# A Mamba-2 layer with two feed-forward parts: the first norm of batch 1 on ScalarE and GpSimd, dt in thirds, and other orders around the scan

**Trace summary.** How to read it: one execution, slowest core, us unless ns; L and a number is a source line. 1 busy time by engine, 2 the same in 40 slices (tenths; PEclk the granted TensorE clock), 3 DMA queues, 4 the chain that set the end, 5 groups by cost and what they waited for, 6 DMA issues and landing times.

```text
span 489.5 us, 6236 instructions
## 1 busy us (share of the span) xinstructions
PE 472.6 (97%) x2112; PEld 377.4 (77%) x2112; DVE 312.1 (64%) x534; ACT 236.5 (48%) x444; POOL 206.7 (42%) x236
## 2 busy tenths in 40 slices
PE   7998999999999899999999899999999999999995
PEld 7876777776777678888788778888888888888884
DVE  3793676745787766677988989866948523411233
ACT  5887767776567765645233344224815530032300
POOL 6834464525662687676787000010014342133321
PEclk9999999999999999999999999999999999999999
DMA  8532021012213324442333066411300000200001
GB/s 247 206 109 68 20 86 66 21 44 105 89 46 126 109 77 160 153 171 98 110 116 116 16 239 212 147 46 37 98 16 1 0 1 12 75 1 0 2 17 68
DMA packets 14431, 40.80 MB, mean 83 GB/s; under 512 B 2368, under 2 KB 2368, under 8 KB 14400
## 3 DMA queue, kind: packets, MB, share of 16 engines
q1 hardware_dynamic: 14400, 40.41, 24.2%
HBM read 38.30 MB, written 2.10 MB: 83 GB/s over the span
## 4 chain that ended last, share of the span: by engine, by line
PE 83%; DVE 9%; issue 3%; ACT 3%; POOL 2%; POOLq 0%; DVEq 0%
PE psA L1622 8%; PE psA L1623 8%; PE psA L1409 6%; PE psA L1411 6%; PE psB L1632 4%; PE psB L1631 4%; PE psA L1415 3%; PE psA L1417 3%; PE psA L1597 3%; PE psA L1601 3%; PE psA L1600 3%; DVE xbc L1164 3%; PE psB L1597 3%; PE psB L1600 2%; PE psB L1601 2%
## 5 line engine op out<-in xcount | busy, mean ns | idle before, releaser
L1622 PE MATMUL psA<-xT_h,q_gu 128*128 128x512 f32 x176 | 70.1, 398 | 0.0
L1623 PE MATMUL psA<-xT_l,q_gu 128*128 128x512 f32 x176 | 69.1, 392 | 0.0
L667 POOL TENSOR_SCALAR var<-mv 128x1 f32<-128x1 f32 x16 | 4.9, 304 | 128.7 <-DVE mv L1056 128.6
L1027 ACT ACTIVATE gate_t<-psA 128x512 f32<-128x512 f32 x22 | 13.1, 597 | 75.1 <-PE psA L1623 75.1
L1361 DVE TENSOR_TENSOR prod_t<-gate_t,psA 128x512 f32<-128x512 f32 x22 | 15.1, 688 | 51.7 <-PE psA L1623 48.6
L812 POOL TENSOR_TENSOR int_l<-prod_t,int_h 128x512 fp32r<-128x512 f32 x22 | 28.7, 1304 | 45.7 <-ACT int_h L1032 45.7
L729 POOL TENSOR_TENSOR beta<-wsum,beta 128x512 fp32r<-128x512 f32 x28 | 36.0, 1309 | 24.8 <-ACT beta L888 24.8
L1622 PEld LDWEIGHTS psA<-xT_h,q_gu 128*128 128x128 f32 x176 | 33.1, 188 | 8.2
L1623 PEld LDWEIGHTS psA<-xT_l,q_gu 128*128 128x128 f32 x176 | 33.1, 188 | 7.4
L1632 PE MATMUL psB<-q_dn,int_l 128*128 128x512 f32 x88 | 34.3, 389 | 0.0
L1631 PE MATMUL psB<-q_dn,int_h 128*128 128x512 f32 x88 | 34.2, 389 | 0.0
(11 more groups left out here) (253 smaller groups left out, 1348.0 us busy)
## 6 DMA issues: line engine op xcount, KB each, us to landing
raw<-in_f_gu_t SPq DMA_DIRECT2D x22, 512.0 KB, 3.4
raw<-in_w_gu_t SPq DMA_DIRECT2D x14, 512.0 KB, 4.1
raw<-in_f_dn_t SPq DMA_DIRECT2D x10, 512.0 KB, 3.5
raw<-in_w_gu_t SPq DMA_DIRECT2D x14, 256.0 KB, 2.6
raw<-in_w_dn_t SPq DMA_DIRECT2D x7, 512.0 KB, 3.4
raw<-in_w_in_t SPq DMA_DIRECT2D x5, 512.0 KB, 4.0
x<-in_hidden SPq DMA_DIRECT2D x8, 256.0 KB, 4.7
out<-x SPq DMA_DIRECT2D x8, 256.0 KB, 2.0
```

The lines of the kernel that those rows point to most:

```text
L1622: nc.tensor.matmul(ps, w, seq(xT_h, k, b), start=k == 0, stop=False)
L1623: done = nc.tensor.matmul(ps, w, seq(xT_l, k, b), start=False, stop=k == KD - 1)
```

**Starting point.**

| what | value |
|---|---|
| time, median of 3 | 493.44 us |
| profiled execution: its time / its span | 491.24 us / 489.5 us |
| TensorE busy | 472.6 us, 97% |
| VectorE, ScalarE, GpSimd busy | 312.1, 236.5, 206.7 us |
| mean granted clock of TensorE | 0.998 of full speed |
| 36 to 48 us: TensorE, VectorE busy | 10.23, 4.87 us |
| 150 to 170 us: TensorE busy | 18.60 us of 20 |
| 170 to 200 us: TensorE busy | 28.72 us of 30 |
| 240 to 280 us: TensorE, VectorE busy | 38.47, 35.88 us of 40 |
| 280 to 320 us: TensorE, VectorE busy | 38.79, 36.08 us of 40 |
| 440 to 489.5 us: TensorE busy | 43.63 us of 49.5 |

**Task.**

```python
def rmsnorm(x, w):
    return x * jax.lax.rsqrt(jnp.mean(x * x, axis=-1, keepdims=True) + EPS) * w

h = rmsnorm(x, ln1_w)
h = x + mamba2(h, ...)        # w_in, causal conv of 4 taps, silu, dt, scan in chunks of 128, gate, w_out
h2 = rmsnorm(h, ln2_w)
mlp = silu(h2 @ gate_w.T) * (h2 @ up_w.T) @ down_w.T       # 1792 wide
x = layernorm(x + h + mlp)
gate, up = bitlinear(x, w_gate), bitlinear(x, w_up)        # weights rounded to -1, 0, 1; 1376 wide
x = layernorm(x + bitlinear(gate * up, w_down))
# within mamba2:
zxbcdt = x @ w_in.T
dt = jax.nn.softplus(dt + dt_bias)
a = dt * -jnp.exp(A_log)
```

**Modification.** The mean squares, scales and turns of batch 1's four tiles come later in the list, and the scaling, which was one instruction on VectorE, is now one on ScalarE (times the reciprocal deviation) and one on GpSimd (times the weight). The dt of a batch is split in three steps, which for batch 0 come behind j = 0, 1 and 2, not behind j = 5. The residual sum on GpSimd waits for VectorE's scaled tile. At the end of the scan and in the loop several steps are put in another order or split.

```diff
-    steps += [("norm1", 4), ("norm1", 5), ("dt", 0), load("in", 1), ("norm1", 6), ("norm1", 7)]
-    steps.append(load("in", 2))
+    steps += [("dt", 0), load("in", 1), load("in", 2)]
...
+        if j < 3:
+            steps.append((("dtturn", "dtlog", "dtend")[j], 0))
+        if j in (0, 1):
+            steps += [("norm1", NC + 2 * j), ("norm1", NC + 2 * j + 1)]
...
+        if 1 <= j <= NC:
+            steps.append(("scale1", NC + j - 1))
-        if j == 6:
+        if j == 5:
             steps.append(("until", 0, 0))
-        if 1 <= j <= NC:
-            steps.append(("turn1", NC + j - 1))
+        if NC <= j < 2 * NC:
+            steps.append(("turn1", j))
...
         steps += after + [("conv", 0, j)] + last
-        if j == 5:
-            steps.append(("dtturn", 0))
...
-        if s == NX + NZ - 1:
-            steps += before + first + after + [("thigh", NC - 1), ("tlow", NC - 1)] + second + [("gsplit", 0)]
+        if s == NX + NZ - 2:
+            steps += before + first + after + second + [load("ga", s + 2)] + last
+        elif s == NX + NZ - 1:
+            steps += before + first + after + second + [("thigh", NC - 1), ("gsplit", 0, 0)]
...
-    steps += [("p1", NPRE - 1), ("p2", NPRE - 2), load("gb", 1), ("p2", NPRE - 1)]
+    steps += [("p1", NPRE - 1), ("trest", NC - 1), ("tlow", NC - 1), ("a22", 0), ("gsplit", 0, 1),
+              ("p2", NPRE - 2), load("gb", 1), ("a22", 1), ("p2", NPRE - 1)]
...
-            steps.append(("gsplit", f + 1))
+            steps += [("gsplit", f + 1, 0), ("gsplit", f + 1, 1)]
+        steps.append(("p5", f))
         if f + 2 < FM:
-            steps.append(load("gb", f + 2))
+            steps += [load("gb", f + 2), ("a22", f + 2)]
-        if f == FM - 1:
-            steps.append(load("dn", 0))
...
-        steps.append(("p5", f))
...
+        if f == FM - 2:
+            steps.append(load("dn", 0))
...
-        if f in (8, 10, 12):
+        if f in (8, 10):
             loads_now, halves = ternary()
             steps += loads_now
-        if f >= 8:
+        if 8 <= f < 12:
             steps.append(halves.pop(0))
-    steps += [("p4", FM - 1), load("dn", 1), ("m1", FM - 1)]
+    steps += [("m1", FM - 1), ("p4", FM - 1), load("dn", 1)]

     for f in range(FM):
+        steps.append(("act", 0, f + 2) if f + 2 < FM else ("act", 1, f + 2 - FM))
         if f % 2 == 0 and f // 2 + 2 < FM // 2:
             steps.append(load("dn", f // 2 + 2))
-        steps.append(("act", 0, f + 2) if f + 2 < FM else ("act", 1, f + 2 - FM))
...
-            if tern and f in (2, 4):
+            if tern and f in (0, 2, 4):
...
                 elif kind == "outproj":                                    # GpSimd
                     ...
                     reciprocal_deviation(step, sq[:, i:i + 1], 1.0 / D)
-                    pool.wait_ge(*freed_b(step))
+                elif kind == "xsum":
+                    t = tile_of(step)
+                    pool.wait_ge(nrm_ready, NC + t + 1)
                     nc.gpsimd.tensor_tensor(x[:, t, :], x[:, t, :], nrm[:, t % 2, :], ALU.add).then_inc(u_ready, 1)
...
+                elif kind == "scale1":                                     # GpSimd
+                    pool.wait_ge(scaled, t - NC + 1)
+                    nc.gpsimd.tensor_tensor(xn[:, t, :], xn[:, t, :], ln1_sb[:], ALU.mult).then_inc(scaled_nrm, 1)
...
+                elif kind == "scale1":                                     # ScalarE
+                    s.wait_ge(rstd_ready, i + 1)
+                    nc.scalar.activation(xn[:, t, :], x[:, t, :], ACT.Copy, scale=rstd[:, i:i + 1]).then_inc(scaled, 1)
```

More of the change, by code:

```diff
@@ L68, in scan_parts @@
                 decay.append(("until", b, r + 1))
+            if r >= 2:
+                decay.append(("xsum", b, r - 2))
             leave = [("outproj", b, r - 1)] if 1 <= r <= NC else []
@@ L95, in build_schedule @@
         if j == NX + NZ - 1:
-            steps.append(("dtturn", 1))
+            steps += [("dtturn", 1), ("dtlog", 1)]
         steps += after + [("conv", 0, j)] + last
-        if j == 5:
-            steps.append(("dtturn", 0))
     sums = [("sumgu", f) for f in range(FF)] + [("sumdn", p) for p in range(FF // 2 + 1)]
@@ L109, in build_schedule @@
         steps += before + ([("conv", 1, j - 1)] if convolve else []) + [("inproj", 1, j)] + after
+        if j == 0:
+            steps.append(("dtend", 1))
         steps += ([("conv", 1, j)] if convolve else []) + last
@@ L114, in build_schedule @@
             steps.append(load(*sums.pop(0)))
-        if j >= NX + NZ - 2:
-            steps.append(load("ga", j - (NX + NZ - 2)))
+        if j == NX + NZ - 1:
+            steps += [load("ga", 0), load("ga", 1)]
         if j == NX:
@@ L133, in build_schedule @@
         elif turned and s < NX + NZ - 3:
-            steps += before + first + [("turn2", 1, *turned), ("thigh", *turned)] + second
+            steps += before + first + [("turn2", 1, *turned), ("thigh", *turned), ("trest", *turned)] + second
             steps += [step for step in after if step[0] != "turn2"] + [("tlow", *turned)] + last
@@ L140, in build_schedule @@
                 if step[0] == "turn2":
-                    steps.append(("thigh", step[2]))
+                    steps += [("thigh", step[2]), ("trest", step[2])]
             steps += second + [("tlow", c) for c in turned] + last
-        if s + 2 < NPRE:
+        if s + 2 < NPRE - 1:
             steps.append(load("ga", s + 2))
@@ L166, in build_schedule @@
         if f + 1 < FM:
-            steps.append(("gsplit", f + 1))
+            steps += [("gsplit", f + 1, 0), ("gsplit", f + 1, 1)]
+        steps.append(("p5", f))
         if f + 2 < FM:
-            steps.append(load("gb", f + 2))
-        if f == FM - 1:
-            steps.append(load("dn", 0))
-        if f + 1 in filler:
-            steps.append(load("ga", filler[f + 1]))
-        steps.append(("p5", f))
-        if f == FM - 1:
-            steps += [("act", 0, 0), ("act", 0, 1)]
+            steps += [load("gb", f + 2), ("a22", f + 2)]
         if f in filler:
@@ L181, in build_schedule @@
             steps.append(("silu0", f))
+        if f + 1 in filler:
+            steps.append(load("ga", filler[f + 1]))
+        if f == FM - 2:
+            steps.append(load("dn", 0))
+        if f == FM - 1:
+            steps += [("act", 0, 0), ("act", 0, 1)]
         steps.append(("p3", f))
@@ L421, in layer_kernel @@
         nrm_ready = sem("nrm_ready")
+        scaled = sem("scaled")
+        scaled_nrm = sem("scaled_nrm")
         xTh_ready = sem("xTh_ready")
@@ L559, in by_tile @@
             return columns.rearrange("p (t d) -> p t d", d=D)
+        halves_of_sums = (slice(RAW // 2, RAW), slice(0, RAW // 2))
         def raw_arrived(eng, n):
@@ L724, in weight_sums, with low_part_of_sums @@
                 nc.gpsimd.tensor_tensor(s4, a12, s2, ALU.subtract).then_inc(wsum_ready, 1)
[L726 to L730, removed]
+            def low_part_of_sums(f, i):
+                cols = halves_of_sums[i]
+                pool.wait_ge(gb_high, 2 * f + i + 1)
+                nc.gpsimd.tensor_tensor(beta[:, f % 2, 1, cols], wsum[:, f % 2, cols],
+                                        beta[:, f % 2, 0, cols].bitcast(F32), ALU.subtract).then_inc(gb_low, 1)
             def up_to_query(t):
@@ L758, in _ @@
                 elif kind == "gsplit":
-                    low_parts_of_sums(at[0])
+                    low_part_of_sums(*at)
                 elif kind == "norm1":
@@ L762, in _ @@
                     reciprocal_deviation(step, sq[:, at[0]:at[0] + 1], 1.0 / D)
+                elif kind == "scale1":
+                    t = at[0]
+                    pool.wait_ge(scaled, t - NC + 1)
+                    nc.gpsimd.tensor_tensor(xn[:, t, :], xn[:, t, :], ln1_sb[:], ALU.mult).then_inc(scaled_nrm, 1)
                 elif kind == "prepare":
@@ L881, in _ @@
                 elif kind == "gsplit":
-                    f = at[0]
+                    f, i = at
                     if f >= 2:
                         s.wait_ge(*done_p("p3", f - 2))
[L886 to L889, removed]
+                    cols = halves_of_sums[i]
+                    s.wait_ge(wsum_ready, 2 * f + i + 1)
+                    nc.scalar.activation(beta[:, f % 2, 0, cols], wsum[:, f % 2, cols], ACT.Copy).then_inc(gb_high, 1)
                 elif kind == "norm1":
@@ L897, in _ @@
                     prepare()
+                elif kind == "scale1":
+                    t = at[0]
+                    i = norm_number(("norm1", t))
+                    s.wait_ge(rstd_ready, i + 1)
+                    nc.scalar.activation(xn[:, t, :], x[:, t, :], ACT.Copy, scale=rstd[:, i:i + 1]).then_inc(scaled, 1)
                 elif kind == "thigh":
@@ L902, in _ @@
                     nc.scalar.activation(tT_h[:, 0:2, :, chunk(c)], t_f[:, 0:2], ACT.Copy).then_inc(t_high, 1)
+                elif kind == "trest":
+                    c = at[0]
```

(21 more changed lines are left out.)

**Predicted.** The prediction took TensorE to bound the kernel, busy 472.6 of 489.5 us. Gains of 1.7, 1.6, 1.3 and 0.5 us, together 5.1 us, took 493.44 to 488.3 us, range 485.6 to 491.6 us.

**After the run.** Run time stayed within half a per cent, down by 0.3%.

The changed kernel took 491.38 us, the median of 14 runs (490.48 to 494.0), against 493.12 us of the kernel before in 14 runs (491.98 to 494.07). The ratio is 0.997, 95% interval 0.9956 to 0.9984: 1.7 us or 0.3% faster, where 5.1 us were forecast. The profiled execution has a span of 489.4 us, the one of before 489.5 us.

The account below looks back on a forecast made before the run.

Parts of the forecast that it names:

- the start: Scan's chunk 0: its 1.8 us wait for ScalarE's silu shrinks through earlier dt and four scalings off VectorE; 1.7 us gained.
- the end of the scan: Scan's end: a product's 1.8 us wait for ScalarE's copy L983 shrinks as weight-sum splitting moves partly behind it; 1.6 us gained.
- the loop and the start of down: Late loop: 1.3 us of the wait for VectorE's sums gained; start of down: 0.5 us of the wait for L1270.
- The reason given for the scaling of 1.23 us: Scan's last tile: scaling took 1.23 against 0.75 us beside the residual sum; counted within the scan-end gain of 1.6 us.
- The strongest way to the other side: ScalarE load at 15 to 30 us stalls TensorE 4 us, loop order costs 3 us: 495.3 us; slower: 0.05.

**Why the prediction was wrong.**

The forecast was 5.1 us faster, 488.3 us; measured were 1.7 us, 491.38 us. The direction was right and the range just held it, but the sum of four terms was three times what came, and two of the terms are what failed. That the range held it is luck: the start missed by 3.1 us and the end of the scan by 1.9 us, and the loop and the start of down came out 1.4 us better than forecast. **The main cause of the small gain is the new start: it was to give 1.7 us and costs 1.4 us by the trace.** With the start alone put back as it was, the kernel took 489.55 us instead of 491.38 us; the kernel before, timed beside each, took 492.54 and 493.12 us. That makes 1.8 us by the medians as they are, 1.25 us against the kernel before, and 1.0 us among the runs with a mean clock of 0.996 or more.

- **The start (forecast -1.7 us, measured +1.4 us; this step failed).** The forecast took the old wait of 1.8 us ahead of the scan's first chunk for removed, because dt comes earlier and VectorE loses four scalings. That wait did go. But the forecast put no cost on moving the dt steps (the small VectorE steps that make the scan's time step, 0.17 us each), and looked at GpSimd only for free time. Moved to between 19 and 34 us, they run beside GpSimd's low parts (2.4 us each) and the multiplications that the change gave it (1.3 us each), and six of them, with all their inputs in SBUF, stood until GpSimd's operation ended: 8.65 us lost. The scalings saved are 5.2 us and not the 3 us of four times 0.75 us, because one of the four had been held in the same way in the kernel before, at 20.14 us, and took 2.88 us. The convolutions behind the dt steps freed their PSUM bank late and TensorE stood 3.0 us. With GpSimd's three 2.4 us operations moved to VectorE, 3.7 us more work for it, the stand fell to 1.8 us and the kernel took 489.65 us. With the dt steps back at their late place and the turns of batch 1 still late, the dt steps took 0.17 or 0.18 us again, but TensorE stood 1.8 us for ScalarE, in the trace behind its Exp and Ln and their table loads (490.70 us).
- **The end of the scan (forecast -1.6 us, measured +0.3 us; this step failed too).** The wait of 1.8 us for ScalarE's copy is gone from its place, as forecast. The forecast did not read the new list to the end: the load of alpha, the raw weight block of a later gate product, now stands ahead of the last scaled tile, so VectorE waited 1.73 us for alpha's high part and began to scale 3.7 us after the reciprocal deviation was ready, and TensorE waited 1.3 us for the tile. With those two steps exchanged, the stretch from the first gate product (p1) to the first product of the loop (p6) took 56.34 us instead of 57.91 us (57.63 us before). A smaller part of the same kind: two alpha loads in a row ahead of a state copy made a wait of 1.3 us; with one of them a block earlier the wait was gone, worth 0.5 us net by the trace (490.00 us).
- **The reason given for the scaling of 1.23 us was wrong.** The forecast blamed GpSimd's residual sum beside the last scaled tile. In the trace of before that sum ended at 162.04 us and the scaling began at 162.51 us; a weight sum of GpSimd ran beside it. With the residual sum behind it and the tile scaled at the old place in the list it took 1.22 us, again beside a weight sum. In the changed kernel's trace all eight scalings of this kind took 0.74 or 0.75 us.
- **The loop and the start of down (forecast -1.3 and -0.5 us, measured -1.7 and -1.5 us; the waits were the right ones, the size too small).** The waits for VectorE's sums in the loop (2.1 us) and for its last tile of activations at the start of down (1.2 us) went in full, where the forecast credited 1.8 us of the 3.3. It put the 2.1 us late in the loop; only 1.24 us of them stood there, at 278.76 us, and 0.84 us in the loop's second round, at 179.85 us. These orders alone, on the kernel before, gave 488.52 us, 4.2 us less from the first p6 to the last stage; the new end of the scan took 1.0 us of that back in the second round. The ternary block moved to the last stage cost nothing there: from its first matmul to the end 129.73 us before, 129.75 us after.
- **The strongest way to the other side** was that ScalarE, overloaded between 15 and 30 us, makes TensorE stand some 4 us, and that the loop's new order costs 3 us more. TensorE did stand, 3.0 us from 33.9 us on, but the wrong engine was named: it was VectorE, held by GpSimd between 19 and 34 us. The new orders of the loop and of the start of down did not cost 3 us but gave 3.2 us.

**What to carry to other kernels.**

Before small VectorE steps are moved to an earlier place, look at what GpSimd does there: a step of 0.17 us out of SBUF costs what is left of GpSimd's operation, here up to 2.2 us, while one that reads PSUM was not held. Work taken off VectorE and given in part to GpSimd can cost more than it saves: four scalings of 5.2 us together were moved, and 8.65 us were lost in the steps beside. A step that takes several times as long as its like in the trace of before (2.88 against 0.75 us) is the sign to look for.
When an order is changed, read the new list of each engine up to the next hand-over: what stands in front of the step that another engine waits for, and what does that wait for. And when one stretch gains and another loses, compare stretch by stretch from a common matmul, since whole spans differ by over 1 us from run to run for other reasons.

**What the runs showed of the hardware.**

A stand of TensorE of about 3 us costs more than itself in some executions. Two further kernels kept the changed start: one puts the last scaled tile ahead of a load of alpha, the other the load of alpha 0 one block earlier. In both TensorE stood 2.9 us ahead of block 6, as in the changed kernel, and then the granted clock fell. The first of them, TensorE's windows (length, busy; granted clock, DMA share, GB/s):

```profile
32.00:36.00 4.00, 1.12 (x7) 1.00 0.24 93
36.00:38.00 2.00, 2.00 (x8) 0.77 0.00 0
38.00:40.00 2.00, 2.00 (x6) 0.50 0.00 0
40.00:42.00 2.00, 2.00 (x12) 0.87 0.00 0
42.00:44.00 2.00, 2.00 (x12) 1.00 0.57 168
```

At 0.50, which is 1.2 GHz, it did 6 matmuls in 2 us where it does 12 at 1.00, and the stretch from the first projection matmul to the scan's first chunk took 33.96 and 33.94 us in the two, against 32.59 us in the changed kernel's own profiled execution, whose clock stayed at 1.00 through the same stand. So such a fall costs 1.4 us, and it does not always come. In the changed kernel with the dt steps put back to their late place it came after a stand of 1.8 us (0.50 from 46 to 48 us) and cost 1.2 us up to chunk 0. The Trainium skill's "TensorE: Matmul & The Clock Gate", section "What's actually happening", describes these two levels, half rate being the default and activity lifting it; the trace agrees, with 0.50 behind a stand and 1.00 again later.

Of the timed runs only the clock of the whole span is on record, so it can't be told where in them the clock fell. But it goes with the time: seven of the changed kernel's runs at 0.996 or 0.997 took 490.48 to 491.12 us, the other seven, at 0.991 to 0.994, took 491.63 to 494.0 us. The four runs with the start put back were all at 0.997 or 0.998. Among runs at 0.996 or more the start costs 1.0 us (490.58 against 489.55 us by the medians), so up to 0.8 us of the 1.8 us between the medians may be such falls.
